# A graph network's edge order by source in units of two chunks in place of four

## What was changed

The order by source gets units of two chunks (`G_SRC = 2`): 392 + 24 = 416 units, 832 chunks. The order by destination keeps units of four. `build_unit_tiles` and `build_sums` take the size from the order; `build_sums` uses buffers of two chunks and 14 of them in place of seven of four in layer 1. The numbers of buffers for the placing matrices and of PSUM sums, the batch of four units and the distance of eight units stay as they are, so they span half as many chunks. The degree work keeps its 200 steps, one for every second unit. `build_unit_tiles` also limits the tile number to 24, for both orders. Layer 2's pass has the same sizes as before.

```diff
+G_SRC = 2
 def build_unit_tiles(nc, c, tag, o, pool_work=None):
+    size = o["g"]
+    units, once = units_of(size), CHUNKS_S // size
-        tile, less, cnt, none = sb("tile", [P, UNITS_S]), sb("less", [P, TILES - 1, UNITS_1]), ...
+        tile, less, cnt, none = sb("tile", [P, units]), sb("less", [P, TILES - 1, once]), ...
+                own(v.tensor_scalar(tile[:, 0:once], tile[:, 0:once], float(TILES - 1), None, ALU.min))
-                own(v.tensor_tensor(less[:], row_of(tile[:, 0:UNITS_1], TILES - 1), col_of(tile[:, UNITS_1:], UNITS_1), ALU.is_lt))
+                own(v.tensor_tensor(less[:], row_of(tile[:, 0:once], TILES - 1), col_of(tile[:, once:], once), ALU.is_lt))
                 own(v.tensor_reduce(cnt[:], less[:], AX, ALU.add))
...
-                    to = slice(CHUNKS_S + b * G, CHUNKS_S + b * G + G)
+                    to = slice(CHUNKS_S + b * size, CHUNKS_S + b * size + size)
 def build_sums(nc, c, tag, table, o, w, acc, degrees=None):
-    lanes = LANES_D if degrees else LANES_S
+    size, units = o["g"], units_of(o["g"])
+    lanes = (LANES_D if degrees else LANES_S) * G // size
+    per = G // size
-        rows = [ctx.enter_context(nc.sbuf_tensor(f"{tag}_rows{l}", [P, G, D], F32)) for l in range(lanes)]
+        rows = [ctx.enter_context(nc.sbuf_tensor(f"{tag}_rows{l}", [P, size, D], F32)) for l in range(lanes)]
...
-                for u in range(UNITS_S):
+                for u in range(units):
                     l = u % lanes
                     if u >= lanes:
                         pool.wait_ge(s["batch_summed"], batches_of(u - lanes))
-                    for g in range(G):
+                    for g in range(size):
...
-                for n in range(UNITS_S + BEHIND):
-                    if n < UNITS_S:
+                for n in range(units + BEHIND):
+                    if n < units:
                         last = make_hot(n)
                     if n >= BEHIND:
                         last = add(n - BEHIND, n)
                     last.then_inc(s["step"], 1)
-                    if 0 <= n - DEG_BEHIND < N_D:
-                        make_ends(n - DEG_BEHIND, own)
+                    if n % per == 0 and 0 <= n // per - DEG_BEHIND // per < N_D:
+                        make_ends(n // per - DEG_BEHIND // per, own)
...
-                    if u < N_D:
-                        pe.wait_ge(s["ends_ready"], u + 1)
+                    n = u // per
+                    if u % per == 0 and n < N_D:
+                        pe.wait_ge(s["ends_ready"], n + 1)
+def units_of(g):
+    return CHUNKS_S // g + TILES - 1
-            by_src = alloc_order(nc, early, "src", ("node", "row", "w"))
+            by_src = alloc_order(nc, early, "src", ("node", "row", "w"), G_SRC)
```

More of the change, by code:

```diff
@@ L398, in build_unit_tiles @@
 def build_unit_tiles(nc, c, tag, o, pool_work=None):
+    size = o["g"]
+    units, once = units_of(size), CHUNKS_S // size
     with ExitStack() as ctx:
         sb = lambda n, sh, d=F32: ctx.enter_context(nc.sbuf_tensor(f"{tag}_{n}", sh, d))
-        tile, less, cnt, none = sb("tile", [P, UNITS_S]), sb("less", [P, TILES - 1, UNITS_1]), sb("cnt", [P, TILES - 1]), sb("none", [P, TILES - 1])
-        base, again = sb("base", [P, UNITS_S]), sb("again", [P, TILES - 1])
-        first_p = ctx.enter_context(nc.psum_tensor(f"{tag}_p", [P, UNITS_1], F32))
+        tile, less, cnt, none = sb("tile", [P, units]), sb("less", [P, TILES - 1, once]), sb("cnt", [P, TILES - 1]), sb("none", [P, TILES - 1])
+        base, again = sb("base", [P, units]), sb("again", [P, TILES - 1])
+        first_p = ctx.enter_context(nc.psum_tensor(f"{tag}_p", [P, once], F32))
         with phase(nc, tag, "pe", "chain") as s, nc.Block() as block:
@@ L416, in _ @@
             def _(pe):
-                nc.tensor.matmul(first_p[:], c["first"][:], o["node"][:, 0:CHUNKS_S].rearrange("p (u g) -> p u g", g=G)[:, :, 0],
+                nc.tensor.matmul(first_p[:], c["first"][:], o["node"][:, 0:CHUNKS_S].rearrange("p (u g) -> p u g", g=size)[:, :, 0],
                                  start=True, stop=True).then_inc(s["pe"], 1)
@@ L424, in _ @@
                 dve.wait_ge(s["pe"], 1)
-                own(v.tensor_scalar(tile[:, 0:UNITS_1], first_p[:], -62.0, 1.0 / R, ALU.add, ALU.mult))
-                own(v.tensor_scalar(tile[:, 0:UNITS_1], tile[:, 0:UNITS_1], 8388608.0 * 1.5, -8388608.0 * 1.5, ALU.add, ALU.add))
-                own(v.tensor_copy(tile[:, UNITS_1:], c["iota"][:, 1:TILES]))
-                own(v.tensor_tensor(less[:], row_of(tile[:, 0:UNITS_1], TILES - 1), col_of(tile[:, UNITS_1:], UNITS_1), ALU.is_lt))
+                own(v.tensor_scalar(tile[:, 0:once], first_p[:], -62.0, 1.0 / R, ALU.add, ALU.mult))
+                own(v.tensor_scalar(tile[:, 0:once], tile[:, 0:once], 8388608.0 * 1.5, -8388608.0 * 1.5, ALU.add, ALU.add))
+                own(v.tensor_scalar(tile[:, 0:once], tile[:, 0:once], float(TILES - 1), None, ALU.min))
+                own(v.tensor_copy(tile[:, once:], c["iota"][:, 1:TILES]))
+                own(v.tensor_tensor(less[:], row_of(tile[:, 0:once], TILES - 1), col_of(tile[:, once:], once), ALU.is_lt))
                 own(v.tensor_reduce(cnt[:], less[:], AX, ALU.add))
@@ L431, in _ @@
                 own(v.tensor_scalar(again[:], cnt[:], -1.0, 0.0, ALU.add, ALU.max))
-                own(v.tensor_scalar(again[:], again[:], float(G), None, ALU.mult))
+                own(v.tensor_scalar(again[:], again[:], float(size), None, ALU.mult))
                 own(v.tensor_copy(o["again"][:, 0:TILES - 1], again[:]))
                 own(v.tensor_scalar(base[:], tile[:], float(R), None, ALU.mult))
-                own(v.tensor_tensor(base[:, UNITS_1:], base[:, UNITS_1:], none[:], ALU.add))
+                own(v.tensor_tensor(base[:, once:], base[:, once:], none[:], ALU.add))
                 own(v.tensor_copy(o["tile"][:], tile[:]))
                 for b in range(TILES - 1):
-                    at = dve.value_load(o["again"][0:1, b:b + 1], min_val=0, max_val=CHUNKS_S - G)
-                    to = slice(CHUNKS_S + b * G, CHUNKS_S + b * G + G)
+                    at = dve.value_load(o["again"][0:1, b:b + 1], min_val=0, max_val=CHUNKS_S - size)
+                    to = slice(CHUNKS_S + b * size, CHUNKS_S + b * size + size)
                     for n in o["copied"]:
-                        last = v.tensor_copy(o[n][:, to], o[n][:, bass.ds(at, G)])
+                        last = v.tensor_copy(o[n][:, to], o[n][:, bass.ds(at, size)])
                 own(last)
-                node = o["node"][:].rearrange("p (u g) -> p u g", g=G)
-                own(v.tensor_tensor(node, node, col_of(base[:], G), ALU.subtract))
+                node = o["node"][:].rearrange("p (u g) -> p u g", g=size)
+                own(v.tensor_tensor(node, node, col_of(base[:], size), ALU.subtract))
 def order_by_src(nc, c, I, o):
@@ L607, in build_sums @@
 def build_sums(nc, c, tag, table, o, w, acc, degrees=None):
-    assert UNITS_S % BATCH == 0 and HOTS_S >= BEHIND + BATCH and SLOTS_S >= BEHIND + BATCH and BATCH % 2 == 0
-    lanes = LANES_D if degrees else LANES_S
+    assert units_of(o["g"]) % BATCH == 0 and HOTS_S >= BEHIND + BATCH and SLOTS_S >= BEHIND + BATCH and BATCH % 2 == 0
+    size, units = o["g"], units_of(o["g"])
+    lanes = (LANES_D if degrees else LANES_S) * G // size
+    per = G // size
     with ExitStack() as ctx:
-        rows = [ctx.enter_context(nc.sbuf_tensor(f"{tag}_rows{l}", [P, G, D], F32)) for l in range(lanes)]
-        hot = [ctx.enter_context(nc.sbuf_tensor(f"{tag}_hot{l}", [P, G, R], F32)) for l in range(HOTS_S)]
+        rows = [ctx.enter_context(nc.sbuf_tensor(f"{tag}_rows{l}", [P, size, D], F32)) for l in range(lanes)]
+        hot = [ctx.enter_context(nc.sbuf_tensor(f"{tag}_hot{l}", [P, size, R], F32)) for l in range(HOTS_S)]
         banks = [ctx.enter_context(nc.psum_tensor(f"{tag}_sum{l}", [R, 2, D], F32)) for l in range(SLOTS_S // 2)]
@@ L637, in _ @@
                         pool.wait_ge(s["batch_summed"], batches_of(u - lanes))
-                    for g in range(G):
-                        k = u * G + g
+                    for g in range(size):
+                        k = u * size + g
                         nc.gpsimd.indirect_dma_start(rows[l][:, g, :], None, table, bass.IndirectOffsetOnAxis(ap=o["row"][:, k:k + 1], axis=0)
@@ L706, in _ @@
             def _(pe):
-                for u in range(UNITS_S):
+                for u in range(units):
                     l = u % lanes
                     pe.wait_ge(s["step"], u + 1)
-                    pe.wait_ge(s[f"rows_in{l}"], 16 * G * (u // lanes + 1))
-                    for g in range(G):
-                        last = nc.tensor.matmul(slot(u), hot[u % HOTS_S][:, g, :], rows[l][:, g, :], start=(g == 0), stop=(g == G - 1))
+                    pe.wait_ge(s[f"rows_in{l}"], 16 * size * (u // lanes + 1))
+                    for g in range(size):
```

(25 more changed lines are left out.)

## The computation

```python
def _L1_gnn_ref(x, edge_index, edge_type, weights):
    row, col = (edge_index[0], edge_index[1])
    index = row * N_EDGE_TYPE + edge_type
    num_seg = n * N_EDGE_TYPE
    gathered = x[col]
    sums = jax.ops.segment_sum(gathered, index, num_segments=num_seg)
    cnt = jax.ops.segment_sum(jnp.ones((index.shape[0],), x.dtype), index, num_segments=num_seg)
    mean = sums / jnp.maximum(cnt, 1.0)[:, None]
    return mean.reshape(n, -1) @ weights
```

## The kernel as it stood

| what | value |
|---|---|
| time, median of 3 runs | 9273.95 us (9271.48 to 9282.44) |
| time of the profiled execution | 9286.02 us |
| its span in the trace | 9284.2 us |
| mean granted TensorE clock | 0.834 of full speed |
| busy: PE, VectorE, GpSimd, ScalarE | 66%, 57%, 47%, 22% of the span |
| gathers of layer 1's sum pass | start from 3156.9 to 4264.2 us |

### One profiled run, no edit

How to read it: one execution, slowest core, us unless ns; L and a number is a source line. 1 busy time by engine, 2 the same in 40 slices (tenths; PEclk the granted TensorE clock), 3 DMA queues, 4 the chain that set the end, 5 groups by cost and what they waited for, 6 DMA issues and landing times. The chain is left out here.

```text
span 9284.2 us, 96347 instructions
## 1 busy us (share of the span) xinstructions
PE 6157.8 (66%) x28010; PEld 4815.4 (52%) x28010; DVE 5292.0 (57%) x14545; ACT 2033.5 (22%) x4839; POOL 4334.2 (47%) x4412
## 2 busy tenths in 40 slices
PE   0110369999967777775755555554965788886699
PEld 0110248888744466664533333343853677774466
DVE  7995579999845555553332222383114688887433
ACT  0000125555422100001120000022212333333322
POOL 0000036666667777776567777402020777771000
PEclk9999779999978888886867777775987777777799
DMA  0001023333301433332013333203860333331000
GB/s 21 0 0 28 10 84 97 97 97 97 78 11 42 119 105 105 105 105 55 8 24 105 105 105 105 75 1 107 305 218 23 98 98 98 98 98 34 12 14 21
DMA packets 405087, 698.69 MB, mean 75 GB/s; under 512 B 154168, under 2 KB 267809, under 8 KB 404071
## 3 DMA queue, kind: packets, MB, share of 16 engines
q0 software_dynamic: 206848, 480.28, 19.1%
q1 hardware_dynamic: 197726, 212.28, 7.2%
HBM read 633.06 MB, written 59.07 MB: 75 GB/s over the span
## 5 line engine op out<-in xcount | busy, mean ns | idle before, releaser
L735 POOL DMA_INDIRECT att_rows<-el_table,dst_order_row x1600 | 1564.1, 978 | 1198.8 <-POOLq L90 546.9
L712 PE MATMUL sum_sum<-sum_rows,sum_hot 128*125 128x256 f32 x3520 | 1218.0, 507 | 860.6 <-DMA sum_rows<-el_table,dst_order_row 464.9
L712 PEld LDWEIGHTS sum_sum<-sum_rows,sum_hot 128*125 128x125 f32 x3520 | 835.6, 249 | 1167.4 <-issue 810.0
L575 POOL DMA_INDIRECT dst_order_record<-records,dst_order_edge x784 | 811.0, 1034 | 403.1 <-issue 236.2
L640 POOL DMA_INDIRECT sum_rows<-el_table,dst_order_row x880 | 835.7, 950 | 295.1 <-issue 265.6
L640 POOL DMA_INDIRECT sum_rows<-rel_table,src_order_row x880 | 840.4, 955 | 274.9 <-issue 265.9
L662 DVE TENSOR_TENSOR gnn_acc<-gnn_acc,sum_sum 125x256 f32 x440 | 182.0, 414 | 1204.4 <-PE sum_sum L712 1200.4
L1216 PE MATMUL att_sum<-att_rows,att_hot 128*125 128x265 f32 x1440 | 474.5, 485 | 2.5 <-DVE att_rows L1107 2.4
L899 PE MATMUL att_sum<-att_rows,att_hot 128*125 128x257 f32 x1760 | 438.2, 391 | 0.0
L875 PE MATMUL att_found<-gnn_to_dst,att_hot_t 125*128 x1760 | 421.2, 382 | 0.5 <-issue 0.5
L939 ACT ACTIVATE att_rows<-att_rows,att_p 128x257 f32<-128x257 f32 x880 | 375.9, 499 | 7.1
(11 more groups left out here) (804 smaller groups left out, 13369.7 us busy)
## 6 DMA issues: line engine op xcount, KB each, us to landing
block_w<-in_L_ffn_W_dram SPq DMA_DIRECT2D x112, 512.0 KB, 6.3
block_w<-in_L_ffn_W_dram SPq DMA_DIRECT2D x56, 1024.0 KB
att_rows<-el_table,dst_order_row POOLq DMA_INDIRECT x1600, 2.8
rel_table<-open_st SPq DMA_DIRECT2D x25, 784.0 KB
sum_rows<-rel_table,src_order_row POOLq DMA_INDIRECT x880, 2.7
sum_rows<-el_table,dst_order_row POOLq DMA_INDIRECT x880, 2.7
dst_order_record<-records,dst_order_edge POOLq DMA_INDIRECT x784, 2.3
pairs<-zeros SPq DMA_DIRECT2D x1, 7168.0 KB
```

Source lines behind the costliest of these rows:

```text
L575: nc.gpsimd.indirect_dma_start(o["record"][:, k, :], None, o["records"], bass.IndirectOffsetOnAxis(ap=o["edge"][:, k:k + 1], axis=0)).then ...
L712: last = nc.tensor.matmul(slot(u), hot[u % HOTS_S][:, g, :], rows[l][:, g, :], start=(g == 0), stop=(g == G - 1))
L735: nc.gpsimd.indirect_dma_start(rows[l][:, g, 0:width], None, table, bass.IndirectOffsetOnAxis(ap=o["row"][:, k:k + 1], axis=0)).then_inc(s ...
```

## Timing with the edit

The kernel now needs 0.5% less time.

| what | before | after |
|---|---|---|
| time, median of 5 runs | 9273.95 us (9268.92 to 9282.44) | 9230.04 us (9220.18 to 9233.89) |
| ratio, 95% interval | | 0.995 (0.9939 to 0.9961) |
| profiled execution, its span | 9286.02, 9284.2 us | 9220.18, 9218.4 us |
| layer 1's sum pass, first to last gather starts | 3156.9 to 4264.2, 1107.3 us | 3176.4 to 4220.1, 1043.7 us |
| pass and its tail, to the first matmul of the stage behind it (4275.9, 4229.6) | 1119.0 us | 1053.2 us |

What follows compares the result with a forecast made beforehand. GpSimd's issue of row gathers was taken to bound layer 1's sum pass. Terms of -60 + 10 + 1, about -50 us, gave a forecast of 9223 us, range 9195 to 9250; faster by over 0.2% with 0.93.

Steps and rivals of the forecast that it cites:

- GpSimd's issue sets the pace: Layer 1's sum pass: GpSimd issues row gathers one after the other, 1.257 us each; TensorE and VectorE follow.
- 48 fewer are worth 60 us: Layer 1's sum pass: 832 chunks gathered for 880 removes 48 x 1.257 = 60 us from the limiting queue.
- GpSimd would not begin to wait for buffers: Layer 1's sum pass: buffers hold 28 chunks either way, and a batch freeing them is eight chunks, not sixteen.
- VectorE's 196 more additions, priced at 149 us: Layer 1's sum pass: each addition 0.42 us after 0.34 us, about 149 us, fitting into 407.3 us of waiting.
- The 0.34 us of idle time that the prediction added to each: VectorE in layer 1's sum pass: 0.34 us for fetching the tile number before each 0.42 us addition.
- the preparation costs 10 us on the longer comparison and reduction: Preparation on VectorE: comparing every unit with every tile and its reduction, 5.1 us each, stand alone and double: +10 us.
- under 1 us more for the minimum: Preparation: the added minimum in both orders costs under 1 us.
- the slower side: Layer 1's sum pass: TensorE at slow speed, 104 batches each exposing two additions, +158 us, near 9380 us; slower 0.03.
- That -50: Whole kernel: forecast sum of -60 for gathers, +10 for comparison and reduction, +1 for the minimum, about -50 us.

## Afterwards

### Why the prediction was right

The main cause of the 44 us that the kernel gained (9273.95 to 9230.04 us) is the number of gathers that GpSimd issues in layer 1's sum pass: 832 for 880, which took 63.6 us off the time from the first to the last of them (1107.3 to 1043.7 us). With units of four and 832 gathers the same stretch took 1044.7 us; with units of two and 48 gathers put back it took 1106.6 us, and the kernel 9292.9 us. The size of the unit, the amount of matmul work and the clock changed between these kernels; the stretch followed the count, within 1 us.

- That GpSimd's issue sets the pace, 1.257 us for a gather, and that 48 fewer are worth 60 us: right. The stretch shrank by 63.6 us, since a gather also took 1043.7 / 831 = 1.256 us on average for 1107.3 / 879 = 1.260 us. GpSimd is busy 0.95 us for one and its next starts 0.30 us later, while the rows land 2.8 us after issue (median) and the DMA engines are occupied 37% of the pass. The Trainium skill, Perfetto Trace Analysis, section "What 'DMA-bound' means", says that a solid row of DMA slices on the issuing engine shows descriptors being generated and not data being moved. The trace agrees so far as the 0.95 us are over long before the rows land at 2.8 us; what GpSimd does in them no run here shows.
- That GpSimd would not begin to wait for buffers: right, 0.9 us after and 1.8 us before. With seven buffers of two chunks in place of fourteen it waited 9.6 us, nearly all at once at the start.
- That VectorE's 196 more additions, priced at 149 us, would fit into its 407.3 us of waiting before additions: they fitted, but the price was too high and the place was another. The additions were busy 80.6 us longer (171.9 for 91.3 us). The 0.34 us of idle time that the prediction added to each, read at the very end of the pass, hardly occurs elsewhere: such waits sum to 2.0 us before and to 2.0 us after. The wait for TensorE before additions stayed at 403.0 us. The idle time that VectorE lost is the 118.8 us for which it had waited for TensorE before writing the degree work's matrices, which became 0.7 us; with units of four and 832 gathers it was 118.3 us, with units of two and 880 gathers 0.7 us, so it goes with the size of the unit. Had that second wait been looked up, it would have been the better argument.
- That the preparation costs 10 us on the longer comparison and reduction and under 1 us more for the minimum: the two cost 9.8 us, and the start of layer 0 moved by 12.1 us. The term was 1 us short: the wider matmul and the wider steps around the comparison were not counted. Not in the forecast at all were 5 to 7 us in layer 0's attention pass, which has the same code in every kernel: 1215.1 and 1215.5 us in the two profiles with units of four, 1220.4 to 1221.9 us in the three with units of two. Their cause is open.
- That the pass could end on the slower side if TensorE fell to its slow speed throughout and each of the 104 batches, after which buffers come free, left two additions with nothing beside them: it did not. The granted clock of the pass rose from 0.81 to 0.87, and even 0.81 with 832 gathers, in units of four, gave 1044.7 us. A pass at the slow speed throughout did not occur in any run.

The measured parts are -63.6 us for the gathers, -2.2 us for a shorter tail behind the last one, +12.1 us for the preparation and +5 to +7 us in layer 0: about -47 us. The forecast had -50 us, and the medians differ by 44 us, with 36 to 57 us by the interval of the ratio. That -50 came so near is in part luck: the pass gained about 6 us more than the 60 us forecast, and layer 0 lost about as much, which the forecast did not have. What is left between -47 and -44 cannot be told from the spread of the stages behind the pass, which took between 4988.8 and 5019.8 us in five profiles.

### What to carry to other kernels

Where one engine issues indirect gathers one after the other and waits for nothing, the pass is its count of gathers times its pace, and padding is priced like work: halving the unit of padding was worth 48 x 1.26 us here, and the additions that it nearly doubled on VectorE were free, since VectorE stayed under that pace. Look for what the smaller unit makes larger outside the pass: here the preparation gave 12 us back, 9.8 of them for a comparison of every unit with every tile and its reduction, alone on their engine. And compare stages that nobody touched over several profiles: layer 0 gave another 5 to 7 us back. Buffers for a prefetching queue may be sized by the start of the pass, when the consumer is not yet running: half as many cost one wait of 9.3 us and nothing after that.

### What the runs showed of the hardware that was not expected

TensorE's granted clock in the pass was 0.81 of full speed with units of four, both with 880 and with 832 gathers, and 0.84 to 0.88 with units of two (0.87 after the change, 0.84 with 48 gathers put back, 0.88 with half the buffers). The two levels are 1.2 and 2.4 GHz; a value between is an average over the pass. With units of four TensorE stood idle for 2.17 us in one place of the pass before and then took 3.51 us for four chunks; with units of two, two chunks took 1.10 us in some places and 2.04 us in others, after waits of 0.38 to 1.39 us, as the timeline of the kernel after shows near the end of the pass, where the degree work is over (granted clock from 4212 to 4225 us: 0.73):

```profile
4213.00 1.10 PE L718 MATMUL sum_sum<-sum_rows,sum_hot 128*125 128x256 f32 x4 [0.63 <-DMA sum_rows<-rel_table,src_order_row]
...
4215.49 2.04 PE L718 MATMUL sum_sum<-sum_rows,sum_hot 128*125 128x256 f32 x4 [1.39 <-DVE gnn_acc L668]
...
4218.04 2.04 PE L718 MATMUL sum_sum<-sum_rows,sum_hot 128*125 128x256 f32 x4 [0.51 <-DMA sum_rows<-rel_table,src_order_row]
...
4220.45 2.02 PE L718 MATMUL sum_sum<-sum_rows,sum_hot 128*125 128x256 f32 x4 [0.38 <-DMA sum_rows<-rel_table,src_order_row]
...
4222.99 1.10 PE L718 MATMUL sum_sum<-sum_rows,sum_hot 128*125 128x256 f32 x4 [0.51 <-DMA sum_rows<-rel_table,src_order_row]
```

What raised the clock was not tried by itself. The time of the pass did not follow it: 0.81 and 0.87 gave 1044.7 and 1043.7 us for 832 gathers. The faster TensorE was idle longer in its turn: 316 us of the pass at 0.87, 302 us at 0.81.
